# Scatters that go on past a barrier, and loads issued ahead of barriers, in a four-layer attention and mixture-of-experts kernel

## What was changed

GpSimd no longer waits at barrier 0: it only adds its one to the semaphore and scatters on. Of the 24 pairs left, the first ten wait for nothing new; pair 10 and each later one also wait until one more chunk of the shared expert has been added to the residual. SyncE issues the padding rows before barrier 1 instead of behind it (as soon as the block table is ready). It issues layer 0's first two result loads before barrier 2, behind a wait of its own for the result scatters; barrier 7 is gone, with the same wait of SyncE in its place.

```diff
@@ attention, SyncE
-                if lay == 1:
-                    y_load(None, 0)
-                    y_load(None, 1)
@@ SyncE
+            def pads():
+                sp.wait_ge(MO[0]["tab"], 1)
+                for x in range(E):
+                    row = sp.value_load(padrow[0:1, x:x + 1], min_val=0, max_val=XROWS - SLOT)
+                    sp.dma_start(xg[0][bass.ds(row, SLOT), :], a["pads"][x * SLOT:(x + 1) * SLOT, :]).then_inc(pad_done, 16)
+
+            def scattered(lay):
+                for b in range(RBUF):
+                    sp.wait_ge(ys[b], 32 * (1 + lay // 3) * len(range(b, NB, RBUF)))
+
             def experts(lay):
                 m = MO[lay]
-                sp.wait_ge(m["tab"], 1)
                 if lay == 0:
-                    for x in range(E):
-                        row = sp.value_load(padrow[0:1, x:x + 1], min_val=0, max_val=XROWS - SLOT)
-                        sp.dma_start(xg[0][bass.ds(row, SLOT), :], a["pads"][x * SLOT:(x + 1) * SLOT, :]).then_inc(pad_done, 16)
                     sp.wait_ge(pad_done, 16 * E)
+                else:
+                    sp.wait_ge(m["tab"], 1)
@@
                 if lay == 0:
                     spread_k(1, None, 0)
+                scattered(lay)
+                if lay == 0:
+                    y_load(None, 0)
+                    y_load(None, 1)
+                else:
+                    results_in()
@@
             ctx_load(1, None, 1)
+            pads()
             barrier(sp, 1)
@@
             experts(3)
-            barrier(sp, 7)
-            results_in()
@@ attention_routed, GpSimd
                 norm(CHUNKS - 1)
                 if lay == 0:
-                    barrier(e, 0)
+                    e.drain().then_inc(phase_done, 1)
                 for k in range(8 * (NG - 3), 8 * NG):
+                    c = k - 8 * NG + CHUNKS - 2
+                    if lay == 0 and c >= 0:
+                        e.wait_ge(su_x, c + 1)
                     scatter(k)
@@ the other four streams: barrier 7 removed
-            barrier(e, 7)
```

More of the change, by code:

```diff
@@ L389, in heads_in @@
                         sp.dma_start(vsum[:, v, :], src[:, v, :, :]).then_inc(raw_ld, 16)
[L391 to L400, removed]
                 def x_piece(k):
@@ L466, in prefill, with y_load @@
                                  pad.broadcast_to([REGION // SLOT, SLOT, XW])).then_inc(pad_done, 16)
+            def pads():
[6 more added lines that the diff above has]
+                    sp.wait_ge(ys[b], 32 * (1 + lay // 3) * len(range(b, NB, RBUF)))
+            def y_load(i, u):
+                m = MO[0]
+                if i is None:
+                    src = yg[u * 2 * CW:(u + 1) * 2 * CW, :]
+                    if u >= 2:
+                        sp.wait_ge(m["c_ok"], u - 1)
+                else:
+                    src = yg[bass.ds(sp.snap(i * (4 * CW) + u * 2 * CW), 2 * CW), :]
+                    sp.wait_ge(m["c_ok"], val(i, u, 1, -1))
+                sp.dma_start(yin[u % 2], src.rearrange("(t p c) d -> p t c d", p=P, c=2)).then_inc(m[f"yi{u % 2}"], 16)
             def experts(lay):
                 m = MO[lay]
-                sp.wait_ge(m["tab"], 1)
                 if lay == 0:
-                    for x in range(E):
-                        row = sp.value_load(padrow[0:1, x:x + 1], min_val=0, max_val=XROWS - SLOT)
-                        sp.dma_start(xg[0][bass.ds(row, SLOT), :], a["pads"][x * SLOT:(x + 1) * SLOT, :]).then_inc(pad_done, 16)
                     sp.wait_ge(pad_done, 16 * E)
+                else:
+                    sp.wait_ge(m["tab"], 1)
                 for k in range(4):
```

## The computation

```python
x = x + jnp.tanh(g_xattn[0]) * _L0_xattn_ref(_layernorm(x), ctx_1024, ctx_1024, ...)
x = x + jnp.tanh(g_ffn[0]) * _L0_ffn_ref(_layernorm(x), ...)
# _L0_ffn_ref
top_v, top_i = jax.lax.top_k(probs, 2)
gates = jax.nn.softmax(top_v, axis=-1)
comb = jnp.sum(jax.nn.one_hot(top_i, E) * gates[..., None], axis=1)
for e in range(E):
    out = out + comb[:, e, None] * _swiglu(normed, gate_up_w[e], down_w[e])
out = out + _swiglu(normed, shared_gate_up_w, shared_down_w)
```

## Where the time went without the edit

| item | value |
|---|---|
| median of three runs | 2807.76 us |
| profiled execution, its own time | 2805.07 us |
| span of the profile | 2803.3 us |
| mean granted clock of TensorE, share of full | 0.914 |
| TensorE matmul busy | 2291.2 us (82%) |
| VectorE busy | 1564.6 us (56%) |
| ScalarE busy | 1410.4 us (50%) |
| GpSimd busy | 960.1 us (34%) |
| DMA queue of the indirect scatters (software_dynamic) | 17280 packets, 35.95 MB, 3.8% of 16 engines |
| DMA queues that carry instructions | 134 packets, 2.20 MB and 87 packets, 0.71 MB |
| last result scatter of layer 3 starts | 2757.85 us |
| first load of layer 3's results is issued | 2762.86 us |

### One profiled run, no edit

How to read it: one execution, slowest core, us unless ns; L and a number is a source line. 1 busy time by engine, 2 the same in 40 slices (tenths; PEclk the granted TensorE clock), 3 DMA queues, 4 the chain that set the end, 5 groups by cost and what they waited for, 6 DMA issues and landing times. The chain is left out here.

```text
span 2803.3 us, 65888 instructions
## 1 busy us (share of the span) xinstructions
PE 2291.2 (82%) x23798; PEld 1665.6 (59%) x23798; DVE 1564.6 (56%) x4193; ACT 1410.4 (50%) x2147; POOL 960.1 (34%) x1041
## 2 busy tenths in 40 slices
PE   5887873479997799979999998899778887179992
PEld 3554552369997455557777775555545555169882
DVE  4788885234443788732222224899768887323332
ACT  4665651123332577744455444777656665034441
POOL 4457664414444222200000000122112455735444
PEclk8999886689999899979999999999979998589996
DMA  3322221046665344446200000333213333157777
GB/s 104 97 88 74 86 77 55 31 126 205 208 208 159 91 121 119 119 154 297 122 0 0 0 0 25 100 103 104 84 50 84 102 94 97 52 179 225 215 215 223
DMA packets 180687, 315.05 MB, mean 112 GB/s; under 512 B 27985, under 2 KB 102745, under 8 KB 179482
## 3 DMA queue, kind: packets, MB, share of 16 engines
q1 hardware_dynamic: 116658, 152.24, 18.8%
q10 hardware_dynamic: 46528, 123.96, 13.4%
q0 software_dynamic: 17280, 35.95, 3.8%
HBM read 221.60 MB, written 112.59 MB: 119 GB/s over the span
## 5 line engine op out<-in xcount | busy, mean ns | idle before, releaser
L1866 DVE TENSOR_REDUCE mx<-psS 128x16 f32<-128x1024 f32 x256 | 312.7, 1222 | 199.0 <-PE psS L1350 194.7
L768 POOL DMA_INDIRECT yg<-ysb,yidx x284 | 275.5, 970 | 400.1 <-DVE ysb L2326 207.4
L1361 PEld LDWEIGHTS psT<-ident,work 128*128 128x128 f32 x2048 | 240.0, 148 | 171.1 <-ACT work L889 90.4
L1350 PE MATMUL psS<-kexp,qT 64*64 64x512 f32 x2048 | 289.0, 634 | 46.5 <-DVE work L1868 26.8
L897 ACT ACTIVATE work<-psT 128x1024 f32<-128x1024 f32 x256 | 261.0, 1020 | 129.4 <-PE psT L1361 122.9
L1868 DVE TENSOR_TENSOR work<-psS,mx 128x1024 f32<-128x1024 f32 x256 | 313.5, 1224 | 8.8
L1361 PE MATMUL psT<-ident,work 128*128 128x128 f32 x2048 | 290.0, 287 | 33.0 <-ACT work L889 19.3
L889 ACT ACTIVATE work<-work 128x1024 f32<-128x1024 f32 x256 | 269.6, 1053 | 88.5 <-DVE work L1868 65.3
L558 POOL TENSOR_TENSOR ve<-mv,eps 128x4 f32<-128x4 f32 x81 | 16.2, 200 | 816.7 <-DVE mv L1800 816.1
L1719 PEld LDWEIGHTS psY<-w_ffn,work 128*128 128x128 f32 x1988 | 244.9, 192 | 11.2 <-issue 3.2
L1719 PE MATMUL psY<-w_ffn,work 128*128 128x128 f32 x1988 | 246.0, 276 | 2.8 <-DVE ysb L2326 1.3
(11 more groups left out here) (259 smaller groups left out, 4287.2 us busy)
## 6 DMA issues: line engine op xcount, KB each, us to landing
w_ffn<-in_wmoe ACTq DMA_DIRECT2D x71, 578.0 KB
w_ffn<-in_wmoe ACTq DMA_DIRECT2D x71, 576.0 KB
xg<-in_pads SPq DMA_DIRECT2D x8, 4356.0 KB
rawd<-raw ACTq DMA_DIRECT2D x64, 512.0 KB
vsum<-rawd SPq DMA_DIRECT2D x128, 256.0 KB
xin<-xg SPq DMA_DIRECT2D x142, 132.0 KB
ctxT<-in_ctxT SPq DMA_DIRECT2D x64, 256.0 KB
kexp<-kT SPq DMA_DIRECT2D x1016, 16.0 KB
```

What stands on the lines that cost most here:

```text
L768: e.indirect_dma_start(out=yg, out_offset=bass.IndirectOffsetOnAxis(ap=yidx[:, b, t:t + 1], axis=0), in_=ysb[:, b, t, :], in_offset=None, ...
L1350: m = e.matmul(psS[64 * half:64 * half + 64, 512 * k:512 * k + 512], qT[64 * k:64 * k + 64, b, c:c + SEQ], kexp[64 * k:64 * k + 64, b, :, ...
L1361: m = e.transpose(psT[:, r * P:(r + 1) * P], sc[:, s % 2, 2 * r:2 * r + 2, :].rearrange("p a b -> p (a b)"), ident[:, :])
L1866: e.tensor_reduce(mx[:, :], src, AX, ALU.max).then_inc(s_max, 1)
```

## Expected

No engine was taken as full between barriers 0 and 1; the stalled shared expert, for which barrier 1 waits, was on the path. Gains 34 + 10 + 2 - 4 = 42 us gave 2766 us, range 2748 to 2791 us.

## Measured

The changed kernel takes 2741.78 us (median of four runs, 2737.19 to 2745.45) against 2809.45 us for the kernel before (2800.88 to 2811.54). The profiled executions have spans of 2803.3 and 2735.2 us, 68.1 us apart.

What follows compares the result with a forecast made beforehand.

Steps and rivals of the forecast that it cites:

- how much of the stall comes back: Barrier 0 to 1: of ScalarE's 44.6 us in two unexplained waits, about 34 us expected back, some short stalls staying.
- The harm to the end of attention, priced at 4 us: Ten pairs now run beside attention's end, whose instructions must be loaded too; 4 us taken off the gain.
- the ten pairs done when barrier 0 opened: Ten pairs at 2.55 us each, 25.5 us, fill GpSimd's idle 24.58 us and end about when barrier 0 opens.
- The release by chunks: Shared expert: fourteen pairs released one a chunk; a stall ends no chunk, so no further pair starts and it ends itself.
- The padding rows: Around barrier 1: padding rows and landing go ahead of it, first block load and weights follow directly; 10 us gained.
- The early result loads and the missing barrier 7: Result loads issued earlier and barrier 7 removed: expected to save about 1 us each.
- The inference of held instruction loads: Barrier 0 to 1: ScalarE's 44.6 us read as instruction loads held up behind the scatter burst; marked as inference.

## Afterwards

### Why the prediction was wrong in its size, and right in its way

The prediction was 2766 us, from 2748 to 2791; the kernel took 2741.8 us instead of 2809.5. The direction was right, the gain of 67.7 us was 26 us larger than the 42 forecast.

**The main cause.** GpSimd's indirect DMAs, issued without a pause beside the shared expert, hold ScalarE, VectorE and through them TensorE up for about as long as they go on. The change starts them before barrier 0 and ties the last fourteen pairs to the chunks' progress. With that part alone undone (GpSimd waits at barrier 0 and then scatters all 24 pairs without a pause, the early loads stay), the kernel took 2791.5 us against 2741.8 us: 49.7 us of the gain. In the profiles the stretch between barriers 0 and 1 fell from 113.3 to 64.6 us.

**The step that failed: how much of the stall comes back.** The prediction took 44.6 us as the stall, expected 34 us back because short stalls would stay, and took off 4 us for harm to the end of attention: 30 us net. The traces show 48.7 us. The base was too small: the 44.6 us are the unexplained waits of one line of ScalarE's code, and a second line has two more, 9.12 and 2.15 us long, together 55.9 us. And what stayed was one wait of 3.56 us, not 10 us. An estimate from these figures comes out right: 55.9 less 3.56 us, and less the 0.65 or 1.02 us that ScalarE waits at each of these four places in any chunk, is about 49 us.

**The harm to the end of attention, priced at 4 us, did not occur.** Barrier 0 opens at 470.0 us with the pairs running beside the end of attention, and between 468.2 and 471.4 us in four kernels with GpSimd idle there. The price had no row behind it. The fear had some ground all the same: with all 24 pairs begun at 450 us and not paced, VectorE's block table took 24.4 us instead of 6.6 us. In the changed kernel it was through 16 us after the first scatter, about as long as VectorE went on unslowed in that run; whether that is the reason was not tested. Nor were the ten pairs done when barrier 0 opened, as the prediction had it: GpSimd, which the program lets drain first, sat idle for 7.50 us, began at 453.48 us and was through with them at 478.9 us, 9 us after the barrier.

**The release by chunks works as was argued.** The prediction said that a stalled chunk would stop the scatters and so end its own stall. After the change GpSimd falls silent for 6.59 us near 479 us and ScalarE resumes in that gap. Without the pacing, the early start kept, the kernel took 2775.7 us; with the pacing but the start behind barrier 0, 2762.8 us; with the fourteen pairs released at once after four chunks, 2776.9 us. Each half alone gives a part, 15.8 and 28.7 us. Whether the feedback or the mere pause between pairs does it was not separated.

**The padding rows** were priced at 10 us and gave 9.4 us: from barrier 1 to the experts' first products it is 7.1 us instead of 16.5.

**The early result loads and the missing barrier 7** were put at 1 us each and gave 2.7 us each. From the start of the last result scatter to the first sum of loaded results it is 6.3 us instead of 9.0 in layer 0; from the last scatter to the first load's issue 2.3 us instead of 5.0 in layer 3. The second was there to be read before: 2757.85 to 2762.86 us. That layer 0's 2.7 us reach the end of the kernel is not shown: from its last result scatter to the start of layer 1's feed-forward both profiled executions take 335.9 us.

**The sum.** 48.7 + 9.4 + 2.7 + 2.7, less 1.8 us by which barrier 0 opened later in that execution (the lag is there already when ScalarE takes up the last softmax sums, at 434.00 us before and 435.81 us after, ahead of the scatters that the change moves), makes 61.7 us, or 59.0 us without layer 0's 2.7. The interval of the ratio, 0.9754 to 0.9798, allows 57 to 69 us. The rest of the spans' 68.1 us is made of differences of either sign in stretches whose code the change leaves alone; the largest is 6.0 us at the end of layer 3's attention, a stretch that varies by 6.6 us between the eight profiled executions.

**The inference of held instruction loads is not borne out.** With the fourteen pairs released at once after four chunks, ScalarE stands still for 18.95 us, until 527.40 us, in a loop body that had already run, and no packet of an instruction queue lands from 503 to 563 us; in the kernel before, none lands from 524 to 581 us, and ScalarE's longest wait ends at 533.84 us. With the loop written out as straight code the stretch between the barriers stays at 113.3 us. The Trainium skill, in "Runtime: NRT & Kernel Launch", section "Instruction fetch mechanics", says that a taken branch to code outside the two loaded pages waits for a load; that would have pointed at the loop, and the run without it shows no gain in the stretch. The forecast did not hang on this reading, only on the stalls ending with the scatters. What exactly a burst holds up stays open. The entry of a loop is ruled out, and so is a GpSimd that is merely busy (40 additions in place of the scatters: no such wait, though VectorE slowed); the DMA engines were not full (16.5% busy). What is seen is that instructions start late and do not run longer: VectorE's block table, whose steps wait for one another by semaphores, goes at one step in 1.40 us beside a burst.

### What to carry to other kernels

When engines stand still with nothing in the trace that they wait for, look at what GpSimd issues in that stretch, and whether the stalls end with it; then move the burst to where others are idle or tie it, pair by pair, to the progress of the work it disturbs. When a stall is priced, add up the unexplained waits of all lines of the engine, not the top one. Loads that need only one engine's writes can be issued behind a wait for those writes, by the engine that loads, and not behind a barrier of all engines: here they came 2.7 us earlier each time. And one place is left in this kernel: at the end of layer 3's attention GpSimd still scatters without a pause beside the block table, which takes 24.4 us there and 6.6 us where no burst disturbs it; what pacing would give there was not tried.

### What the runs showed of the hardware

Indirect scatters of GpSimd, one each 1.28 us, stopped engines that waited for none of them for up to 32 us at a time; in a stretch with stalls of 18.95 and 8.55 us the DMA engines were busy only 16.5%. The stalls did not begin with the burst: ScalarE went on for 10 us in the kernel before (first scatter 468.99 us, last unhindered instruction to 478.8 us) and for 4 us where the burst came after four chunks (493.57 and 497.4 us). Beside VectorE's chain of 18 dependent instructions a burst showed as one instruction in 1.40 us, 24.4 us instead of 6.6 us in all, in layer 3 of all eight profiled executions; in the one run that had it in layer 0, VectorE slowed 16 us after the scatters' start. Paced at two scatters in 3.05 us, little slower than the burst's two in 2.55 us, they cost the changed kernel's chunks nothing, and with the later start some 2.5 us in the profiled execution.

GpSimd additions in on-chip memory slowed VectorE's subtract-and-multiply of 128x128 fourfold, from 1.10 to 4.40 us for four; the scatters, in the same place, left it between 1.10 and 1.36 us.

The mean granted clock of TensorE from barrier 0 to barrier 1 rose from 0.74 to 0.92 of the full 2.4 GHz with the stalls gone. In the kernel before, right after the 30.12 us of standing still, the four transposes of a chunk took 1.08 us, and 6 us later 0.60 us.
